# Norms divided into steps, spread over the first FFN or moved to GpSimd, and the output norm's products kept in PSUM

## The diff under test

A layer norm's initial guess now follows its moments in VectorE's program. The three Newton steps are functions of their own. For the output norm of the last Mamba unit they stand in GpSimd's program, in four instructions each instead of three, and the three products that follow are later in VectorE's. For the norms of FFN tiles 1 and 3 and of attention chunk 0 they stay on VectorE, between the FFN's products. For the norms of attention chunk 1 and of FFN tile 2 the Newton steps and the normalising stand in GpSimd's program. The output norm's centred products overwrite the PSUM bank instead of going to an SBUF tile. What hangs on these norms is moved in the tables: the transposes, the routing, the attention's q and k projections (two of eight go to the attention's first steps), weights, biases and masks. The attention's first scores are issued ahead of the last down product. The table of ScalarE moves in the same way and isn't shown.

```diff
     def steps(self, call):
-        return 2 * SC + (3 if self.calls[call] == "act" else 3 + 3 * self.NEWTON)
...
             e.wait_ge(self.done, base + s + 1)
             e.bn_aggr(self.mv[:, s, :], self.st[:, s, :]).then_inc(self.done, 1)
         e.wait_ge(self.done, base + 2 * SC)
+        if self.calls[call] != "act":
+            self.magic_guess(e, call)
+
+    def magic_guess(self, e, call):
+        n, y, half = self.base(call) + 2 * SC, self.homes[call][:, 0:SC], self.homes[call][:, SC:2 * SC]
+        e.wait_ge(self.done, n)
+        e.tensor_scalar(half, self.mv[:, :, 1], EPS, 0.5, ALU.add, ALU.mult).then_inc(self.done, 1)
+        e.wait_ge(self.done, n + 1)
+        e.tensor_scalar(self.h2[:].bitcast(I32), half.bitcast(I32), 1, None, ALU.logical_shift_right).then_inc(self.done, 1)
+        e.wait_ge(self.done, n + 2)
+        e.tensor_scalar(y.bitcast(I32), self.h2[:].bitcast(I32), -1, self.GUESS, ALU.mult, ALU.add).then_inc(self.done, 1)
 
...
-        e.wait_ge(self.done, n)
-        e.tensor_scalar(half, var, EPS, 0.5, ALU.add, ALU.mult).then_inc(self.done, 1)
-        e.wait_ge(self.done, n + 1)
-        e.tensor_scalar(half.bitcast(I32), half.bitcast(I32), 1, None, ALU.logical_shift_right).then_inc(self.done, 1)
-        e.wait_ge(self.done, n + 2)
-        e.tensor_scalar(y.bitcast(I32), half.bitcast(I32), -1, self.GUESS, ALU.mult, ALU.add).then_inc(self.done, 1)
         for step in range(self.NEWTON):
-            at = n + 3 + 3 * step
+            self.newton_step(e, call, step)
+
+    def newton_step(self, e, call, step):
+
+        y, half = self.homes[call][:, 0:SC], self.homes[call][:, SC:2 * SC]
+        new = y if step < self.NEWTON - 1 else self.r[:]
+        if self.calls[call] == "pool":
+            at = self.base(call) + 2 * SC + 3 + 4 * step
             e.wait_ge(self.done, at)
-            e.scalar_tensor_tensor(self.hy[:], var, EPS, y, ALU.add, ALU.mult).then_inc(self.done, 1)
+            e.tensor_tensor(self.hy[:], half, y, ALU.mult).then_inc(self.done, 1)
             e.wait_ge(self.done, at + 1)
-            e.scalar_tensor_tensor(self.h2[:], self.hy[:], 0.5, y, ALU.mult, ALU.mult).then_inc(self.done, 1)
+            e.tensor_tensor(self.h2[:], self.hy[:], y, ALU.mult).then_inc(self.done, 1)
             e.wait_ge(self.done, at + 2)
-            e.scalar_tensor_tensor(y if step < self.NEWTON - 1 else self.r[:], self.h2[:], 1.5, y, ALU.subtract, ALU.mult).then_inc(self.done, 1)
+            e.tensor_scalar(self.h2[:], self.h2[:], -1.5, None, ALU.add).then_inc(self.done, 1)
+            e.wait_ge(self.done, at + 3)
+            e.tensor_tensor(new, self.h2[:], y, ALU.mult).then_inc(self.done, 1)
+            return
+        at = self.base(call) + 2 * SC + 3 + 3 * step
+        e.wait_ge(self.done, at)
+        e.scalar_tensor_tensor(self.hy[:], self.mv[:, :, 1], EPS, y, ALU.add, ALU.mult).then_inc(self.done, 1)
+        e.wait_ge(self.done, at + 1)
+        e.scalar_tensor_tensor(self.h2[:], self.hy[:], 0.5, y, ALU.mult, ALU.mult).then_inc(self.done, 1)
+        e.wait_ge(self.done, at + 2)
+        e.scalar_tensor_tensor(new, self.h2[:], 1.5, y, ALU.subtract, ALU.mult).then_inc(self.done, 1)
...
         for s in range(SC):
-            e.tensor_scalar(dst(s), src(s), self.mean(s), self.rstd(s), ALU.subtract, ALU.mult).then_inc(self.done, 1)
+            if self.calls[call] == "act":
+                root = self.homes[call][:, s:s + 1].to_broadcast([P, D])
+                e.scalar_tensor_tensor(dst(s), src(s), self.mean(s), root, ALU.subtract, ALU.mult).then_inc(self.done, 1)
+            else:
+                e.tensor_scalar(dst(s), src(s), self.mean(s), self.rstd(s), ALU.subtract, ALU.mult).then_inc(self.done, 1)
...
 PLACES = {
     "pe": {
-        ("f", 0): ((0, "pe_out", 3), (2, "pe_fx", 1), (3, "pe_logits", 1), (5, "pe_ct", 1),),
-        ("f", 1): ((2, "pe_yt", 0), (3, "pe_ax", 0), (4, "pe_qk", 0, 0), (5, "pe_qk", 0, 1), (7, "pe_qk", 0, 2),
-                   (8, "pe_qk", 0, 3), (8, "pe_qk", 0, 4), (9, "pe_qk", 0, 5), (9, "pe_qk", 0, 6),
-                   (9, "pe_qk", 0, 7),),
-        ("a", 0): ((0, "pe_v", 0), (1, "pe_yt", 1), (6, "pe_ax", 1), (8, "pe_qk", 1, 0), (10, "pe_qk", 1, 1),
+        ("f", 0): ((0, "pe_out", 3), (5, "pe_fx", 1), (6, "pe_logits", 1), (9, "pe_ct", 1),),
+        ("f", 1): ((3, "pe_yt", 0), (5, "pe_ax", 0), (6, "pe_qk", 0, 0), (7, "pe_qk", 0, 1), (8, "pe_qk", 0, 2),
+                   (8, "pe_qk", 0, 3), (9, "pe_qk", 0, 4), (10, "pe_qk", 0, 5),),
+        ("a", 0): ((0, "pe_qk", 0, 6), (0, "pe_qk", 0, 7), (0, "pe_v", 0), (1, "pe_yt", 1), (7, "pe_ax", 1), (8, "pe_qk", 1, 0),
+                   (10, "pe_qk", 1, 1),
...
-        ("a", 1): ((6, "pe_yq", 3), (9, "pe_yx", 0), (11, "pe_ao", 0), (14, "pe_yq", 4), (15, "pe_fx", 2),
+        ("a", 1): ((6, "pe_yq", 3), (9, "pe_yx", 0), (11, "pe_ao", 0), (14, "pe_yq", 4), (16, "pe_fx", 2),
...
-        ("f", 2): ((0, "pe_yq", 7), (1, "pe_yx", 1), (2, "pe_ao", 1), (4, "pe_fx", 3), (5, "pe_logits", 3), (7, "pe_ct", 3),),
+        ("f", 2): ((0, "pe_yq", 7), (1, "pe_yx", 1), (2, "pe_ao", 1), (5, "pe_fx", 3), (6, "pe_logits", 3), (8, "pe_ct", 3),),
...
     "dve": {
...
-        ("f", 0): ((-0.5, "dve_yg", 3), (0.5, "dve_post_moments", 3), (0.5, "dve_post", 3), (0.5, "dve_ffn_moments", 1), (0.5, "dve_ffn_finish", 1), (2, "dve_fx", 1),
-                   (3, "dve_route_a", 1), (3.5, "dve_route_b", 1), (8, "dve_cc", 1),),
-        ("f", 1): ((2, "dve_ffn_add", 0), (2, "dve_att_norm", 0), (3, "dve_ax", 0), (7, "dve_qk", 0, 0),
-                   (7.5, "dve_qk", 0, 1), (8, "dve_qk", 0, 2), (8.5, "dve_qk", 0, 3), (8.5, "dve_qk", 0, 4),
-                   (10, "dve_qk", 0, 5),),
-        ("a", 0): ((1, "dve_qk", 0, 6), (1, "dve_qk", 0, 7), (2, "dve_v", 0), (3, "dve_ffn_add", 1),
-                   (6, "dve_att_norm", 1), (7, "dve_ax", 1), (11, "dve_qk", 1, 0), (13, "dve_qk", 1, 1),
+        ("f", 0): ((-0.5, "dve_yg", 3), (0.5, "dve_post_moments", 3), (3, "dve_post", 3), (3, "dve_ffn_moments", 1),
+                   (3.5, "dve_ffn_rstd", 1, 0), (4, "dve_ffn_rstd", 1, 1), (4.5, "dve_ffn_rstd", 1, 2), (4.5, "dve_ffn_apply", 1),
+                   (5.5, "dve_fx", 1), (6.5, "dve_route_a", 1), (7.5, "dve_route_b", 1), (9.5, "dve_cc", 1),),
+        ("f", 1): ((3, "dve_ffn_add", 0), (3, "dve_att_moments", 0), (3.5, "dve_att_rstd", 0, 0), (4, "dve_att_rstd", 0, 1),
+                   (4.5, "dve_att_rstd", 0, 2), (4.5, "dve_att_apply", 0), (5.5, "dve_ax", 0), (7, "dve_qk", 0, 0),
+                   (8, "dve_qk", 0, 1), (9, "dve_qk", 0, 2), (9.5, "dve_qk", 0, 3), (10, "dve_qk", 0, 4),),
+        ("a", 0): ((0, "dve_qk", 0, 5), (1, "dve_qk", 0, 6), (1, "dve_qk", 0, 7), (2, "dve_v", 0), (3, "dve_ffn_add", 1),
+                   (6, "dve_att_moments", 1), (8, "dve_ax", 1), (11, "dve_qk", 1, 0), (13, "dve_qk", 1, 1),
...
-        ("a", 1): ((0, "dve_yn", 2), (8, "dve_yn", 3), (13, "dve_att_add", 0), (13, "dve_ffn_moments", 2), (13, "dve_ffn_finish", 2),
-                   (16, "dve_yn", 4), (17, "dve_fx", 2), (20, "dve_route_a", 2), (24, "dve_route_b", 2),
...
-        ("f", 2): ((-0.5, "dve_yn", 6), (0, "dve_yn", 7), (2, "dve_att_add", 1), (2.5, "dve_ffn_moments", 3), (2.5, "dve_ffn_finish", 3),
-                   (5, "dve_fx", 3), (5.5, "dve_route_a", 3), (6.5, "dve_route_b", 3), (8, "dve_cc", 3),),
+        ("f", 2): ((-0.5, "dve_yn", 6), (0, "dve_yn", 7), (2, "dve_att_add", 1), (2.5, "dve_ffn_moments", 3),
+                   (3, "dve_ffn_rstd", 3, 0), (3.5, "dve_ffn_rstd", 3, 1), (4, "dve_ffn_rstd", 3, 2), (4, "dve_ffn_apply", 3),
+                   (5.5, "dve_fx", 3), (6.5, "dve_route_a", 3), (7.5, "dve_route_b", 3), (9, "dve_cc", 3),),
         ("f", 3): ((3, "dve_ffn_add", 2),),
     },
     "pool": {
...
-        ("f", 0): ((0, "pool_v_zero"), (9, "pool_att_weights"), (10, "pool_mask", 0, 4),
-                   (10, "pool_mask", 4, 4),),
-        ("f", 1): ((2, "pool_mask", 8, 4), (3, "pool_mask", 12, 4), (4, "pool_qk", 0, 0), (4, "pool_qk", 0, 1),
-                   (6, "pool_qk", 0, 2), (7, "pool_qk", 0, 3), (7, "pool_qk", 0, 4), (8, "pool_qk", 0, 5),),
-        ("a", 0): ((0, "pool_qk", 0, 6), (4, "pool_qk", 0, 7), (5, "pool_bp", 0),),
+        ("f", 0): ((0, "pool_post_rstd", 0), (1, "pool_post_rstd", 1), (1, "pool_post_rstd", 2), (8, "pool_att_weights"),
+                   (9, "pool_v_zero"), (10, "pool_mask", 0, 4),),
+        ("f", 1): ((0, "pool_mask", 4, 4), (1, "pool_mask", 8, 4), (3, "pool_mask", 12, 4),
+                   (6, "pool_qk", 0, 0), (7, "pool_qk", 0, 1),
+                   (8, "pool_qk", 0, 2), (8, "pool_qk", 0, 3), (9, "pool_bp", 0), (9, "pool_qk", 0, 4), (10, "pool_qk", 0, 5),),
+        ("a", 0): ((0, "pool_qk", 0, 6), (0, "pool_qk", 0, 7), (6, "pool_att_rstd", 1), (6, "pool_att_apply", 1), (6, "pool_bp", 1),),
         ("a", 1): ((24, "pool_qk", 1, 0), (25, "pool_qk", 1, 1), (25, "pool_qk", 1, 2), (25, "pool_qk", 1, 3),
```

(80 more changed lines are left out.)

## What the kernel has to compute

```python
x = x + mamba(layernorm(x))        # two Mamba layers on [512, 128] per core
x = x + ffn(layernorm(x))
x = x + attention(layernorm(x))    # 16 heads, causal, ALiBi
x = x + ffn(layernorm(x))

def layernorm(x):                  # over the last axis
    return (x - mean(x)) / sqrt(var(x) + 1e-5)

def mamba(x):
    for l in range(2):
        residual = x
        h = mamba_layer(x, l)      # in_proj, conv, silu, x_proj, dt_proj, scan over time, out_proj
        x = layernorm(h) * ln_w[l] + ln_b[l] + residual
    return x

def ffn(x):                        # 8 experts of width 344, top 2 of 8 by softmax weights
    combine = top2_softmax(x @ Ws + bs)
    g, u = einsum('td,edf->tef', x, Wg), einsum('td,edf->tef', x, Wu)
    return einsum('ted,te->td', einsum('tef,efd->ted', silu(g) * u, Wd), combine)
```

## Where the time went without the edit

| what | value |
|---|---|
| median of 3 runs | 412.56 us (409.14 to 417.17) |
| the profiled execution's own time | 409.31 us |
| span of its slowest core | 407.5 us |
| cores' spans | 399.7 to 407.5 us |
| busy TensorE / VectorE / ScalarE / GpSimd | 80% / 74% / 58% / 44% |
| TensorE from 200 to 225 us (FFN before the attention) | 23.00 of 25 us busy, granted clock 1.00 |
| TensorE from 265 to 285 us (early attention) | 17.65 of 20 us busy, granted clock 0.50 |
| TensorE from 345 to 407 us (FFN behind the attention) | 54.33 of 62 us busy, granted clock 1.00 |

### Profiler output for the unedited kernel

One profiled execution on the slowest core, in us unless ns is written; L12 is line 12 of the kernel. 1 busy time (PEld: TensorE's weight loads), 2 busy tenths in 40 slices (PEclk: granted clock), 3 DMA queues, 4 the chain that ended last, 5 costly groups with the idle time before them and its releaser, 6 DMA issues. The chain is left out here.

```text
span 407.5 us, 6175 instructions; the slowest of 8 cores (399.7 to 407.5 us)
## 1 busy us (share of the span) xinstructions
PE 327.2 (80%) x2028; PEld 247.5 (61%) x2028; DVE 302.0 (74%) x744; ACT 236.6 (58%) x476; POOL 178.4 (44%) x145
## 2 busy tenths in 40 slices
PE   8988776987798747683998698689877777799995
PEld 7764434644455423353998698356555556689994
DVE  7779999899979999948755756635467674786662
ACT  1489865777569445402479475445577577545552
POOL 1058896559665966003358475102000000335563
PEclk9999998989898977887999899655579699999999
DMA  7201012001110200003000000000000000000000
GB/s 162 83 0 39 1 40 78 0 0 39 40 39 1 77 2 0 0 0 97 2 1 2 2 1 2 0 0 2 1 2 0 2 2 2 2 2 2 13 2 13
DMA packets 4305, 7.64 MB, mean 19 GB/s; under 512 B 425, under 2 KB 2089, under 8 KB 4274
## 3 DMA queue, kind: packets, MB, share of 16 engines
q1 hardware_dynamic: 4274, 7.25, 6.3%
HBM read 6.99 MB, written 0.26 MB: 18 GB/s over the span
## 5 line engine op out<-in xcount | busy, mean ns | idle before, releaser
L992 POOL TENSOR_TENSOR hidden_lo<-hidden,hidden_hi 128x512 fp32r<-128x512 f32 x44 | 57.0, 1298 | 134.8 <-ACT hidden_hi L971 134.8
L697 POOL TENSOR_TENSOR drive_then_state<-dtu,b_rows 128x1024 f32<-128x1024 f32 x31 | 73.2, 2364 | 48.0 <-ACT b_rows L650 46.9
L706 DVE TENSOR_TENSOR_SCAN drive_then_state<-bank,drive_then_state 128x256 f32<-128x256 f32 x128 | 82.3, 701 | 2.1 <-ACT bank L660 2.0
L660 ACT ACTIVATE bank<-dt,a_neg 128x256 f32<-128x256 f32 x128 | 55.2, 470 | 22.1 <-DVE drive_then_state L706 21.7
L638 PE MATMUL bank<-state_c,ident 128*128 128x512 f32 x128 | 67.9, 653 | 0.0
L615 PE MATMUL bank<-bc_split,row_select 128*128 128x256 f32 x128 | 40.4, 405 | 25.0 <-DVE state_c L715 23.5
L983 DVE TENSOR_TENSOR silu_gate<-silu_gate,bank 128x512 f32<-128x512 f32 x44 | 30.2, 686 | 33.0 <-ACT silu_gate L966 33.0
L971 ACT ACTIVATE hidden_hi<-hidden 128x512 fp32r<-128x512 f32 x44 | 27.8, 632 | 42.5 <-PE bank L928 35.0
L909 PE MATMUL bank<-ffn_xT_hi,ffn_w_hi 128*128 128x256 f32 x176 | 52.2, 297 | 0.0
L910 PE MATMUL bank<-ffn_xT_hi,ffn_w_lo 128*128 128x256 f32 x176 | 50.6, 288 | 0.0
L911 PE MATMUL bank<-ffn_xT_lo,ffn_w_hi 128*128 128x256 f32 x176 | 50.6, 288 | 0.0
(11 more groups left out here) (223 smaller groups left out, 646.8 us busy)
## 6 DMA issues: line engine op xcount, KB each, us to landing
ffn_w_raw<-in_wffn SPq DMA_DIRECT2D x11, 384.0 KB, 3.3
w_in<-in_win SPq DMA_DIRECT2D x2, 256.0 KB, 3.6
probs<-in_wqk SPq DMA_DIRECT2D x1, 512.0 KB, 3.2
row_params<-in_rows SPq DMA_DIRECT2D x1, 396.0 KB
stream<-in_x SPq DMA_DIRECT2D x2, 128.0 KB, 3.0
w_out<-in_wout SPq DMA_DIRECT2D x1, 256.0 KB
probs<-in_rel SPq DMA_DIRECT2D x1, 256.0 KB, 3.5
out_x<-stream SPq DMA_DIRECT2D x2, 128.0 KB, 1.8
```

What stands on the lines that cost most here:

```text
L660: m = e.activation(DECAY[i][:, hh * C:(hh + 1) * C], dt[:, k % 2, hh, :], ACT.Exp, scale=aneg[:, n:n + 1])
L697: e.tensor_tensor(pair[:, :, :, 1:], over_n, over_h, ALU.mult).then_inc(drive_done, 1)
L706: m = e.tensor_tensor_scan(row[:, 1:], DECAY[i][:, hh * C:(hh + 1) * C], row[:, 1:], start, ALU.mult, ALU.add)
L992: e.tensor_tensor(hl[:, g % 2, :], hf[:, g % 3, :], f32(hh_[:, g % 2, :]), ALU.subtract).then_inc(lo_done, 1)
```

## Forecast, written ahead of the run

Where the change acts, the prediction took a block of small VectorE instructions to hold TensorE up. Its terms, 5.5 + 2.5 + 2 + 1 - 1 = 10 us off 412.56, gave 402.5 us, range 396 to 411 us.

## Measured

Faster: a run takes 4.0% less time than it did.

The changed kernel took 392.35 us (median of 10 runs, 390.18 to 402.67), the kernel before 414.13 us in the same set of runs (10 runs, 407.19 to 419.64). Set against each other without the executions in which one die of the chip ran at a lower clock than the other, the ratio is 0.960, with a 95% interval from 0.954 to 0.966: the change made the kernel 4% faster.

A forecast was written before the change was run, and what follows sets the result against it.

The forecast's parts named there:

- The first FFN's block: Start of the first FFN: cutting VectorE's 7.8 us piece of output norm and FFN norm takes 5.5 us off.
- the first attention norm: Norm of attention chunk 0, for whose rows the transposes wait 3.4 us: spreading it out takes 2.5 us off.
- GpSimd's longer chain and two moved projections: GpSimd's chain of 3.4 us and two projections moved from the FFN into the attention: 1 us charged against the gain.
- The norm of FFN tile 3: Other five waits for the FFN's first product, 4.7 us together: cutting tile 3's norm gives back 2 us.
- The attention: Scores wait 5.5 us for the maxima: VectorE, left free by norms going to GpSimd, takes 1 us off.
- The strongest way to the other side: GpSimd's small instructions cost several times 0.2 us, TensorE stands at transposes, second FFN tile late: about 415 us; slower 0.06.

## Looking back

### Why the prediction was right in its direction and short in its size

The prediction was 402.5 us, 10 us less than the 412.56 us of the kernel before, with a range of 396 to 411 us. The direction came as forecast. The gain was larger: the measured median, 392.35 us, lies below the range, and the ratio of 0.960 applied to the 412.56 us of before gives 396.0 us, its lower edge, so a gain of 16.5 us. The sum lacked a term.

**The main cause of the size: a term that wasn't in the sum.** The prediction priced only what happens from the first FFN on, and gave nothing to the edit by which the output norm's centred products stay in a PSUM bank (and FFN tile 0's normalising reads its root from there). With that edit alone on the kernel before, the Mamba scans went from 179.0 to 170.9 us (medians of the cores), and the kernel took 402.56 us against 407.39 us, ratio 0.987 (0.982 to 0.992). With the change minus that edit, the scans took 175.3 to 180.1 us again and the ratio to the kernel before was 0.984 instead of 0.960. The mechanism is in the traces: the pair of instructions that adds the residual took 2.15 us beside a GpSimd multiplication and ended 0.4 us after it, but 0.62 us with nothing beside it; with one operand in PSUM it took 0.61 us beside the same multiplication. VectorE paces the scans (busy for 134 of the 138 us from 33 to 171 us on core 0), and four groups of its instructions fell from 8.8 to 2.5 us there. The trace of the kernel before had shown it: the same line took 0.62 us in one place and 2.15 us in another. The failed step was to look only at the block that TensorE waits for by name, and not at what else the diff edits.

**The first FFN's block and the first attention norm: 5.5 + 2.5 us forecast, less a charge of 1 us for GpSimd's longer chain and two moved projections; measured 6.9 us, in part by luck.** The block of 7.8 us of small VectorE instructions was cut into pieces of 1.7, 2.5 and 1.6 us with products between them, TensorE's longest wait for the FFN's first product fell from 6.7 to 1.9 us, and the stretch from the first gate product to the attention's second scores went from 79.6 to 72.7 us. With the three norms that had gone to GpSimd back on VectorE, the stretch took 73.7 us: it is the dividing that gives this, and the other engine adds 1 us.

The terms behind the sum were sized otherwise. On core 5, TensorE's waits for the first product in this stretch fell from 8.4 to 5.5 us, so by 2.9 us and not 5.5: the long wait went, but eight smaller ones stand where there were five in all. Its wait for the rows of attention chunk 0 fell from 3.4 to 0.7 us, 2.7 us against 2.5. All the waits that the profile names fell by 5.4 us (15.1 to 9.7). Another 1.4 us came out of TensorE's own busy time (64.2 to 62.8 us), for which the sum had no term. Before the change TensorE stood from 184.8 to 191.5 us on that core, and its granted clock was 0.50, the lower of its two levels, from 189 to 195 us and 1.00 again from 197 us; after the change it was 1.00 in every stretch read from 172 to 200 us. From 10 to 20 us after the first gate product the mean clock was 0.66 to 0.73 on all eight cores both before and with the PSUM edit alone, where the block is in one piece, and 1.00 on all eight with the norms divided on VectorE (with the whole change, 1.00 on six cores and 0.83 on two). So the block cost TensorE speed behind the wait as well; how much of the 1.4 us that makes isn't separated.

**The norm of FFN tile 3: 2 us forecast, measured 3.2.** The last stretch went from 73.0 to 69.8 us in every kernel that had this norm divided, and stayed at 73.3 us in the one that had not. From 330 us on, the waits for the FFN's first product were 3.1 us before and are 0.7 us now.

**The attention: a gain of 1 us forecast, measured 0.6 us more than before.** VectorE did get free, and the scores' wait for the maxima fell from 5.5 to 2.2 us. But GpSimd's chain for chunk 1 took 5.0 us where the prediction had 3.4 us (part of its charge of 1 us), since each of its two normalising instructions cost 0.797 us (priced at 0.473 us, from an unlike instruction) and the twelve small ones have some 0.1 us between them. TensorE waited 3.0 us for it. With that norm on VectorE TensorE didn't wait for its rows, but waited 6.4 us for the maxima. The 0.6 us is small beside what the cores differ by with their granted clock: after the change the attention took 70.4 us at a mean clock of 0.82 and 75.6 us at 0.69.

**The strongest way to the other side didn't happen:** it had GpSimd's small instructions at several times the 0.2 us of a copy on 128x4 elements, so that TensorE stands at the transposes and later work is late. They cost 0.19 to 0.22 us. TensorE did stand at those transposes, but for 3.0 us in attention chunk 1 and up to 1.4 us in FFN tile 2, and the FFN behind the attention still gained 3.2 us.

The stretches add up: 7.8 + 6.9 + 3.2 less 0.6 is 17.3 us, against 17.6 us of median spans. The clock's share of the Mamba term is small where it can be read: a core of the kernel before and one of the changed kernel, with the same granted clock in each stretch from 20 to 140 us, ended their scans at 175.4 and 168.6 us, 6.8 us apart, of which the four groups explain 6.4 us. The rest of the 7.8 us of the medians isn't explained.

### What to carry to other kernels

Read one line's instructions at their shortest and their longest, and look at what the neighbour engine did beside the long ones: a VectorE instruction that took 0.34 us alone and up to 2.12 us beside GpSimd holds a wait that the tables of waits here didn't name. Where such an instruction has a PSUM result as its input anyway, leave it there and read it from there. A long side task on an engine that feeds another is worth dividing between that engine's steps before it is worth moving to another engine; here the dividing gave all but 1 us of the first FFN's gain, and moving traded one wait (6.4 us for the maxima) for another (3.0 us for GpSimd's rows and 2.2 us for the maxima), as the receiver needed the result at once.

### What the runs showed of the hardware that was not expected

VectorE's waits for GpSimd stand inside the instruction's own duration, so they count as busy time: 2.15 us for a pair of 128x128 instructions that takes 0.62 us alone, and 1.415 us for a subtraction of 128x2 elements that takes 0.142 us. An instruction that reads one SBUF tile and two columns stood too, 1.84 us against 0.34 us alone; which operands make an instruction stand was not separated by a run. The normalising of 128x128 elements took 0.342 us an instruction on VectorE and 0.797 us on GpSimd, 2.3 times as long, while the steps on 128x2 elements took 0.19 to 0.22 us on GpSimd and 0.16 us on VectorE. The Trainium skill's page "GPSIMD Engine Reference", section "Key points", puts VectorE at about twice GpSimd's speed in elementwise work; the 128x128 rows agree with 2.3, and the small ones are nearer to each other.
